# Two groups of heads in one bank of sums, and hypernetwork blocks turned with neighbouring columns

**Profiler page.** One profiled execution on the slowest core, in us unless ns is written; L12 is line 12 of the kernel. 1 busy time (PEld: TensorE's weight loads), 2 busy tenths in 40 slices (PEclk: granted clock), 3 DMA queues, 4 the chain that ended last, 5 costly groups with the idle time before them and its releaser, 6 DMA issues.

```text
span 194.2 us, 3682 instructions
## 1 busy us (share of the span) xinstructions
PE 176.4 (91%) x1217; PEld 86.6 (45%) x1217; DVE 147.8 (76%) x274; ACT 135.9 (70%) x304; POOL 57.1 (29%) x153
## 2 busy tenths in 40 slices
PE   0599989999999999999999999999999999999940
PEld 0133756554433245343343434455456756745520
DVE  2794648997667999899999989559845723499984
ACT  3032485989779678888889889676655366688891
POOL 8998100177210111111122011108201041011662
PEclk9999999999999999999999999999999999999995
DMA  5999606795998000000000000000000000000002
GB/s 168 371 389 327 211 36 212 255 238 155 281 244 186 7 3 2 3 2 3 5 2 2 5 2 3 6 2 3 0 0 2 3 0 0 0 0 0 5 0 110
DMA packets 7821, 15.74 MB, mean 81 GB/s; under 512 B 1210, under 2 KB 3194, under 8 KB 7546
## 3 DMA queue, kind: packets, MB, share of 16 engines
q1 hardware_dynamic: 7536, 15.37, 26.1%
q0 software_dynamic: 256, 0.13, 0.3%
q10 hardware_dynamic: 10, 0.00, 0.0%
HBM read 10.68 MB, written 4.72 MB: 79 GB/s over the span
## 4 chain that ended last, share of the span: by engine, by line
PE 75%; DVE 10%; ACT 6%; DMA 3%; issue 3%; POOL 1%; DVEq 0%; POOLq 0%; ACTq 0%
PE bank L774 15%; PE bank L744 13%; PE bank L732 7%; PE bank L1007 7%; PE bank L856 6%; PE bank L545 4%; DMA small_w<-in_L_cond_ffn_beta_w 3%; PE bank L981 3%; DVE maxes L1510 2%; PE bank L755 2%; PE bank L827 2%; PE bank L656 2%; PE bank L634 1%; ACT spare L1145 1%; PE bank L759 1%
## 5 line engine op out<-in xcount | busy, mean ns | idle before, releaser
L1510 DVE TENSOR_REDUCE maxes<-bank 128x2 f32<-128x1024 f32 x64 | 77.0, 1222 | 9.6 <-PE bank L732 9.3
L1289 ACT ACTIVATE probs<-bank 128x512 f32<-128x512 f32 x128 | 68.8, 599 | 14.7 <-PE bank L744 11.6
L744 PE MATMUL bank<-Qst,Kst 64*128 64x512 f32 x128 | 43.8, 465 | 0.0
L732 PE MATMUL bank<-Kst,Qst 64*128 64x512 f32 x128 | 39.7, 450 | 0.9 <-DVE maxes L1510 0.8
L774 PE MATMUL bank<-probs,Vst 128*32 128x256 f32 (+1 forms) x408 | 38.1, 445 | 0.1
L744 PEld LDWEIGHTS bank<-Qst,Kst 64*128 64x128 f32 x128 | 18.9, 183 | 25.2 <-ACT probs L1289 16.6
L416 POOL CAST max_split<-maxes 128x8 fp32r<-128x8 f32 x16 | 3.1, 191 | 56.0 <-DVE maxes L1510 56.0
L732 PEld LDWEIGHTS bank<-Kst,Qst 64*128 64x128 f32 x128 | 16.0, 184 | 6.3 <-DVE maxes L1510 5.2
L424 POOL COPY Vst<-spare 128x36 f32<-128x36 f32 x32 | 6.6, 220 | 30.3 <-PE bank L774 30.3
L774 PEld LDWEIGHTS bank<-probs,Vst 128*32 128x32 f32 x408 | 8.1, 107 | 15.7 <-ACT probs L1289 8.9
L1007 PE MATMUL bank<-up_T,hT 128*128 128x512 f32 x32 | 14.9, 599 | 0.0
(11 more groups left out here) (209 smaller groups left out, 270.6 us busy)
## 6 DMA issues: line engine op xcount, KB each, us to landing
hyper<-in_L_cond_Wdd SPq DMA_DIRECT2D x4, 512.0 KB, 5.8
hyper<-in_L_cond_Wdu SPq DMA_DIRECT2D x4, 512.0 KB, 9.2
kept_rows<-Qst SPq DMA_DIRECT2D x8, 256.0 KB, 3.7
kept_rows<-hyper SPq DMA_DIRECT2D x8, 256.0 KB, 3.2
Qst<-kept_rows SPq DMA_DIRECT2D x2, 512.0 KB, 8.3
Kst<-kept_rows SPq DMA_DIRECT2D x2, 512.0 KB, 9.3
Qst<-kept_rows SPq DMA_DIRECT2D x2, 320.0 KB, 4.3
Kst<-kept_rows SPq DMA_DIRECT2D x2, 320.0 KB, 6.1
```

Source lines behind the costliest of these rows:

```text
L732: mm = pe.matmul(S_BUF[n % 2][:, i * L:(i + 1) * L], Qst[at:at + SEP, pair, t * P:(t + 1) * P], Kst[at:at + SEP, pair, :], start=True, sto ...
L744: pe.matmul(ring_bank(key), Kst[at:at + SEP, pair, c * P:(c + 1) * P], Qst[at:at + SEP, pair, :], start=True, stop=True).then_inc(S["ring_ ...
L1289: act.activation(probs[:, c % 2, j, :], ring_bank(("e", g, c, j)), ACT.Exp, scale=ATTN_SCALE).then_inc(S["ring_done"], 1)
L1510: dve.tensor_reduce(maxes[:, pair % 2, :, t], S_BUF[n % 2][:, :].rearrange("p (q k) -> p q k", k=L), AX_X, ALU.max).then_inc(S["s_maxed"], 1)
```

**Old kernel.**

| | before |
|---|---|
| median of 3 runs | 196.06 us (195.77 to 196.57) |
| the profiled execution | 196.07 us, span 194.2 us |
| TensorE busy | 176.4 us (91%) |
| VectorE busy | 147.8 us (76%) |
| ScalarE busy | 135.9 us (70%) |
| GpSimd busy | 57.1 us (29%) |
| chain that ended last | TensorE 75%, VectorE 10%, ScalarE 6%, DMA 3% |

**Task.**

```python
# layer 0: weights from the condition h_lang (2 x 32)
dWd = ((h_lang @ Wdd.T + bdd) * DELTA_SCALE).reshape(B, BN, D)   # Wdd: 16384 x 32
dWu = ((h_lang @ Wdu.T + bdu) * DELTA_SCALE).reshape(B, D, BN)
down = relu(einsum('bld,bnd->bln', x, Wd + dWd) + bd)
x = x + einsum('bln,bdn->bld', down, Wu + dWu) + bu
...
# layer 1: attention, 16 heads of 8 columns
attn = softmax(scale * einsum('bnqd,bnkd->bnqk', q, k), axis=-1)
o = einsum('bnqk,bnkd->bnqd', attn, v)
x = x + a_alpha * (o.transpose(0, 2, 1, 3).reshape(b, l, dm) @ W_o.T)
```

**Patch.** The values of two groups are now staged in two buffers, a group's nine columns at column 0 or 16 of the 32 of each head tile, with zeros elsewhere. Two groups sum into one bank, so that the bank is copied after every second group, a tile has two transpositions instead of four, and the normalisation of a tile is one reciprocal and two multiplications instead of one. The hypernetwork's turned blocks are written with the 32 columns of a row of a piece beside each other, where before 32 elements lay between two columns that TensorE reads in turn.

```diff
@@ -39,6 +39,8 @@
 BY_VECTOR = B * NT - 3
 QBUF = 4
 VW = 32
+BG = 2
+VR = VW // BG
 PB = P // C
 PIECES = 4
 QP = D // PIECES
@@ -142,7 +144,7 @@
         key_bias = sb("key_bias", [P, 1])
         Qst = sb("Qst", [P, PAIRS, L], F32R)
         Kst = sb("Kst", [P, PAIRS, L], F32R)
-        Vst = sb("Vst", [P, NT, GH, VW])
+        Vst = sb("Vst", [P, BG, NT, GH, VW])
         probs = sb("probs", [P, 2, GH, L])
         maxes = sb("maxes", [P, 2, 2, NT])
         max_split = sb("max_split", [P, 2, 2, PARTS, NT])
@@ -167,7 +169,7 @@
         parts = Qst[:, FILLED:PAIRS, :].rearrange("p (o i) l -> p o i l", o=2)
         Vaug = spare[:, 6144:6144 + G * NT * GH * (DH + 1)].rearrange("p (g t j c) -> p g t j c", g=G, t=NT, j=GH)
         max_rows = spare[0:2 * PARTS * NT, 7680:7936].rearrange("p (n l) -> p n l", n=2)
-        hyperT = spare[:, :].rearrange("p (w q r) -> p w q r", w=2, r=C)
+        hyperT = spare[:, :].rearrange("p (w k r q) -> p w k r q", w=2, k=PIECES, r=C)
         xT = probs[:, 0, 0:2, :]
         hyper_rows = [probs[:, 0, 2:4, :].rearrange("p s (x q) -> p (s x) q", q=P),
                       hyper[:, 0, 0:2 * L].rearrange("p (x q) -> p x q", q=P)]
@@ -177,7 +179,7 @@
         out_nat = probs[:, 1, 3, :]
 
 
-        OT_sb = hyper[:, 0, :].rearrange("p (g l) -> p g l", g=G)
+        OT_sb = hyper[:, 0, 0:G // BG * L].rearrange("p (g l) -> p g l", g=G // BG)
         silu_s = hyper[:, 1, 0:1024].rearrange("p (r l) -> p r l", r=2)
         gelu_s = hyper[:, 1, 1024:2048].rearrange("p (r l) -> p r l", r=2)
         qk_full = hyper[:, 1, 2048:3072].rearrange("p (o l) -> p o l", o=2)
@@ -392,7 +394,7 @@
             fill_stacks(LAID, FILLED)
             pool.wait_ge(S["hyper_mm"], 2 * PIECES)
             pool.memset(Vaug[:, :, :, :, DH:DH + 1], 1.0).then_inc(S["v_ones"], 1)
-            pool.memset(Vst[:, :, :, :], 0.0).then_inc(S["vst_zero"], 1)
+            pool.memset(Vst[:, :, :, :, :], 0.0).then_inc(S["vst_zero"], 1)
             pool.wait_ge(S["vst_zero"], 1)
 
             def last_scale_and_shift():
@@ -419,9 +421,11 @@
 
             def stage_values(g, kcs=range(NT)):
                 for kc in kcs:
-                    if g:
-                        pool.wait_ge(S["pv_done"], 4 * g - 3 + kc)
-                    pool.tensor_copy(Vst[:, kc, :, 0:DH + 1], Vaug[:, g, kc, :, :]).then_inc(S["v_staged"], 1)
+                    if g >= BG:
+                        before = g - 1 if g == NT else g - BG
+                        pool.wait_ge(S["pv_done"], NT * before + kc + 1)
+                    at = VR * (g % BG)
+                    pool.tensor_copy(Vst[:, g % BG, kc, :, at:at + DH + 1], Vaug[:, g, kc, :, :]).then_inc(S["v_staged"], 1)
 
             pool.wait_ge(S["vst_zero"], 1)
             pool.wait_ge(S["constants_set"], 3)
@@ -539,7 +543,7 @@
             def hyper_product(w, k):
                 pe.wait_ge(S["hyper_turned"], PIECES * w + k + 1)
                 pe.wait_ge(S["block_ready"], PB)
-                turned = hyperT[:, w, QP * k:QP * (k + 1), :].rearrange("p q (x j) -> p j x q", j=4)
+                turned = hyperT[:, w, k].rearrange("p (x j) q -> p j x q", j=4)
                 rows_out = hyper_bank(w, k).rearrange("p (x q) -> p x q", q=2 * QP)
                 for j in range(4):
                     last = pe.matmul(rows_out[C * j:C * (j + 1), :, QP * (k % 2):QP * (k % 2 + 1)], cond_block[:, :],
@@ -765,14 +769,14 @@
                 pe.wait_ge(S["ring_done"], 1 + max(TURN["e", g, c, j] for j in range(GH)))
                 pe.wait_ge(S["v_staged"], 4 * g + c + 1)
                 if c == 0:
-                    if g:
-                        pe.wait_ge(S["ot_evac"], g)
-                    else:
+                    if g and g % BG == 0:
+                        pe.wait_ge(S["ot_evac"], g // BG)
+                    elif g == 0:
                         pe.wait_ge(S["v_evac"], 1)
                 at, end = (0, L) if half is None else (L // 2 * half, L // 2 * (half + 1))
                 for j in range(GH):
-                    mm = pe.matmul(OT_BANK[VW * j:VW * (j + 1), at:end], Vst[:, c, j, :], probs[:, c % 2, j, at:end],
-                                   start=c == 0 and half != 1, stop=c == NT - 1, tile_position=(0, VW * j), skip_group_check=True)
+                    mm = pe.matmul(OT_BANK[VW * j:VW * (j + 1), at:end], Vst[:, g % BG, c, j, :], probs[:, c % 2, j, at:end],
+                                   start=g % BG == 0 and c == 0 and half != 1, stop=g % BG == BG - 1 and c == NT - 1, tile_position=(0, VW * j), skip_group_check=True)
                 if half != 0:
                     mm.then_inc(S["pv_done"], 1)
 
@@ -823,9 +827,9 @@
                 b, t = divmod(n, NT)
                 if n >= 2:
                     pe.wait_ge(S["o_norm"], n - 1)
-                for hg in range(NT):
+                for hg in range(NT // BG):
                     last = pe.transpose(bank[1 + n % 2][:, hg * P:(hg + 1) * P],
-                                        OT_sb[:, NT * b + hg, t * P:(t + 1) * P], ident[:, :])
+                                        OT_sb[:, NT // BG * b + hg, t * P:(t + 1) * P], ident[:, :])
                 last.then_inc(S["o_tr"], 1)
 
             def normalised_transpose(n):
@@ -852,7 +856,7 @@
                     pe.wait_ge(S["silu_done"], n - 1)
                     pe.wait_ge(S["act_done"], n - 1)
                 elif n == 1:
-                    pe.wait_ge(S["ot_evac"], G)
+                    pe.wait_ge(S["ot_evac"], G // BG)
                 pe.matmul(PAIRS[n % 2][s], gate_hiddenT[:, s, m * P:(m + 1) * P], hT[:, b, :],
                           start=True, stop=True).then_inc(S[("gate_mm", "hidden_mm")[s]], 1)
 
@@ -1277,7 +1281,7 @@
 
             def last_group_out():
                 act.wait_ge(S["pv_done"], NT * G)
-                act.activation(OT_sb[:, G - 1, :], OT_BANK, ACT.Copy).then_inc(S["ot_evac"], 1)
+                act.activation(OT_sb[:, G // BG - 1, :], OT_BANK, ACT.Copy).then_inc(S["ot_evac"], 1)
 
             def step(g, beside=None):
                 for c, j in tiles_of(g):
@@ -1402,8 +1406,9 @@
 
             def turn(w, k):
                 dve.wait_ge(ld_hyper[w][k], 16)
-                dve.transpose(hyperT[:, w, QP * k:QP * (k + 1), :].rearrange("p q r -> p (q r)"),
-                              hyper[:, w, QP * C * k:QP * C * (k + 1)]).then_inc(S["hyper_turned"], 1)
+                dve.transpose(hyperT[:, w, k].rearrange("p r q -> p q r"),
+                              hyper[:, w, QP * C * k:QP * C * (k + 1)].rearrange("p (q c) -> p q c", c=C)
+                              ).then_inc(S["hyper_turned"], 1)
 
             def l0_weights():
                 dve.wait_ge(S["l0_out"], 1)
@@ -1510,8 +1515,8 @@
                 dve.tensor_reduce(maxes[:, pair % 2, :, t], S_BUF[n % 2][:, :].rearrange("p (q k) -> p q k", k=L), AX_X,
                                   ALU.max).then_inc(S["s_maxed"], 1)
 
-            def group_out(g):
-                dve.wait_ge(S["pv_done"], NT * (g + 1))
+            def groups_out(g):
+                dve.wait_ge(S["pv_done"], NT * BG * (g + 1))
                 dve.tensor_copy(OT_sb[:, g, :], OT_BANK).then_inc(S["ot_evac"], 1)
 
             for n in range(8 * G):
@@ -1520,21 +1525,24 @@
                     conditioned_columns(1)
                     first_root(1)
                 at, beyond = divmod(n - UNITS_AHEAD, 8)
-                if beyond == 1 and at >= 2:
-                    group_out(at - 1)
-                elif n == 18:
-                    group_out(0)
+                if beyond == 1 and at >= BG and at % BG == 0:
+                    groups_out(at // BG - 1)
 
 
             def attention_norm(n):
                 b, t = divmod(n, NT)
-                tile = bank[1 + n % 2].rearrange("p (h r) -> p h r", r=VW)
+                tile = bank[1 + n % 2][:, 0:H * VR].rearrange("p (h r) -> p h r", r=VR)
                 dve.wait_ge(S["o_tr"], n + 1)
                 dve.reciprocal(rinv[:, n % 2, :], tile[:, :, DH]).then_inc(S["o_rinv"], 1)
                 dve.wait_ge(S["o_rinv"], n + 1)
-                dve.tensor_tensor(o_tok[:, b, t, :].rearrange("p (h c) -> p h c", c=DH), tile[:, :, 0:DH],
-                                  rinv[:, n % 2, :].unsqueeze(2).to_broadcast([P, H, DH]), ALU.mult
-                                  ).then_inc(S["o_norm"], 1)
+                half = H // 2
+                for g in range(2):
+                    done = dve.tensor_tensor(
+                        o_tok[:, b, t, g * D // 2:(g + 1) * D // 2].rearrange("p (s j c) -> p j s c", s=BG, c=DH),
+                        tile[:, half * g:half * (g + 1), 0:DH].rearrange("p (j s) c -> p j s c", s=BG),
+                        rinv[:, n % 2, half * g:half * (g + 1)].rearrange("p (j s) -> p j s", s=BG).unsqueeze(3).to_broadcast(
+                            [P, GH, BG, DH]), ALU.mult)
+                done.then_inc(S["o_norm"], 1)
 
             def over_tiles(row):
```

(1 more changed line is left out.)

**Effect.** Change in run time: -0.41%.

The changed kernel takes 195.47 us (median of 18 executions, 194.58 to 196.16) against 196.25 us before (195.66 to 196.66): ratio 0.9959, 95% interval 0.9944 to 0.9974, or 0.8 us. The profiled execution took 194.58 us, the lowest of the 18, so that its trace shows more gain than the median.

A forecast was written before the change was run, and what follows sets the result against it. The prediction took the kernel to be bound by a serial chain mostly on TensorE. Opening 2.2, attention 0.5 and normalisation 1.7 us summed to 4.4 us, so 191.7 us, between 189.4 and 194.6.

The forecast's parts named there:

- 2.2 us from the opening: Opening: hypernetwork products fall from 1.32 to about 0.64 us a piece, saving up to 3.3 us, of which about 2.2 are left.
- 0.5 from attention: Attention: four of eight copies of 0.68 us go, but only those standing in the chain count, about 0.5 us.
- 1.7 from the normalisation: Normalisation: half the transpositions and one 0.69 us copy go, against eight more VectorE operations; net about 1.7 us.
- only copies in the chain would count: Attention: TensorE sets the pace, so of the four copies dropped only those in the chain bring time, about 0.5 us.
- The normalisation's own terms: Normalisation: 16 of 32 transposition matmuls go, 2.1 of 4.3 us; eight more VectorE operations cost at most 2.3 us, half in idle time.
- The turn itself should keep its 1.25 us, although it now writes its columns apart.: Opening, VectorE: transposing a hypernetwork piece was to take 1.25 us as before, despite the strided write.
- The way to the other side: Opening: the strided write slows the turn to twice 1.25 us, eight turns add 10 us, about 204 us; slower given 0.11.
- pieces of 0.64 us from the start: Opening, TensorE: each piece was to take about 0.64 us instead of 1.32, as eight value products of the same 256 columns do.
- the work behind the opening: End of the opening: the turns and the work that has to follow them leave about 2.2 of up to 3.3 us.
- five products behind each other: Opening, TensorE: with shorter pieces the five products behind each other save up to 3.3 us.

**Why the prediction was right about the shared bank and wrong about the opening.**

191.7 us was forecast, 4.4 us less than before; 195.47 was measured, 0.8 less. The sum had three terms: 2.2 us from the opening, where VectorE transposes the hypernetwork's eight pieces in blocks (a "turn" each) and TensorE multiplies them; 0.5 from attention; 1.7 from the normalisation.

**The main cause.** The measured outcome is two effects against each other. The shared bank of sums gains 2.2 us: with it alone the kernel took 194.21 us, against 196.42 before. The new layout of the turned blocks loses 1.2: alone it took 197.58 us. The loss comes with VectorE's turn, which writes its columns 128 bytes apart and took 1.83 us instead of 1.25: with everything else changed and the turn writing contiguously, the kernel took 194.31 us, that is, the loss was gone. In the changed kernel's fastest execution eight turns stand in the chain of waits one behind the other, and the opening ended 0.5 us later and not 2.2 earlier. In the one trace of the layout alone TensorE also ran at about half its rate until about 21 us, and the input x, which follows the opening's last product, was transposed 2.0 us later than before; how the 1.2 us split between the two isn't shown.

**Attention and normalisation: right in sum.** 2.2 us were forecast for the two together, and the shared bank alone brought 2.2. In the traces attention gained 0.6 us beyond the opening's shift (the chain stood 0.12 us ahead of the kernel before at 120 us, after an opening 0.49 us late). All of it came from one place, the copy of the first group's sums at 61.86 us, which had stood in the chain; the other copies before 120 us had not. The forecast had said that only copies in the chain would count. From there to the second batch's feed-forward came 1.7 us more (1.82 us ahead at 154.5), 1.3 of them until the first feed-forward products begin (141.55 us before, 140.10 after). The normalisation's own terms were off to both sides: the transpositions saved 1.7 us of TensorE's busy time and not 2.1, and the eight additional multiplications on VectorE, taken as 2.3 us at most with half of it in idle time, brought 0.5 in all, since each half took 0.22 us where a whole one had taken 0.29. That the sum came out at 1.7 is in part luck.

**The step that failed: "The turn itself should keep its 1.25 us, although it now writes its columns apart."** It did not: it took 1.83 us. Writing contiguously again, with everything else changed, brought it back to 1.25 us; writing at a distance of 16 bytes took 1.91 us. So it is the strided write, not the neighbouring read or the work beside it, and the smallest distance that was tried costs already all of it. Both slow writes also step through the blocks in more than one dimension, where the contiguous one has a single run; no run separates that from the distance. The way to the other side that the prediction named, a turn slowed to twice its time, was this one; it came at 1.5 times, but at a far smaller price than its 10 us. Eight turns took 4.7 us more, and only 0.5 of that reached the opening's end in the changed kernel's fastest execution, because in the kernel before VectorE had gaps between its turns and was done with the last one at 16.46 us, 3.35 before TensorE was done with its products. The Trainium skill's page "SBUF — State Buffer", section "Specifications (TRN2)", says that memory lines are 16 bytes and that each crossing to a new one is paid for; the trace agrees, for both distances leave every write on a line of its own, and both took about 1.5 times as long. On TensorE's side the rows show a price too: 1.32 us for a piece read 128 bytes apart, 0.64 for runs of four or of 32 columns.

**A second step, hidden in the first: pieces of 0.64 us from the start.** The prediction took the products' duration from the middle of attention, where TensorE has no pause. In the opening TensorE ran at about half its rate at first: with the turn written contiguously, the first pieces took 1.08 us and eight transpositions 1.97 us at their first place, against 1.09 later. That kernel took 194.31 us, no less than the shared bank alone: of the 2.2 us forecast for the opening nothing came, though the turn kept its 1.25 us. What the pieces gained, the other work between them lost: three groups of small products and transpositions took 1.03, 1.86 and 1.97 us, which in the kernel before took 0.61, 1.05 and 1.09, together 2.1 us more. With 25 products that nobody reads added to keep TensorE busy from 2.3 us on, the pieces took 0.64 us at once and x was transposed 1.2 us earlier, so the rate does depend on what TensorE did before. The kernel then took 193.41 us (0.9845 of before against 0.9896 without, with intervals that just overlap). In the kernel before, the slow strided products kept TensorE occupied for 2.64 of the 3 us from 6 to 9 us (2.16 with the contiguous turn), and the small transpositions at 9.55 us already ran at the full rate (0.61 us for four; 1.04 in the changed kernel). So a part of what the strided read cost was hidden. The Trainium skill's page "TensorE: Matmul & The Clock Gate", section "What's actually happening", says that TensorE's clock is 1.2 GHz by default and that activity releases it to 2.4; the durations agree with two levels of this kind, while the granted clock in the profile reads 1.00, the upper level, throughout the opening.

**A third: the work behind the opening.** Even with the turn at 1.25 us and the pieces at 0.64, the kernel by the medians came out only 0.8 us below the shared bank alone (0.9845 against 0.9884), not 2.2; the forecast had taken 1.1 us off its bound for what has to follow. Of the 1.3 us by which x was transposed earlier than in the kernel before, TensorE then spent 0.76 us waiting for a weight matrix, whose transfer may start only when the last product has read the turned blocks, and which landed at about 24.0 us as before. The bound of 3.3 us for "five products behind each other" doesn't come out of the trace either: between the last turn's end at 16.46 us and the last product's at 19.81 lie fewer than three pieces (two from 15.60 us, one from 18.49) and 0.6 us of transpositions.

**What stays open.** The changed kernel's executions spread over 1.6 us. The trace of its fastest shows TensorE at the full rate from 12.3 us on, while the one trace of the new layout alone, whose products and turns begin the opening almost alike, shows half the rate until about 21 us and x transposed 1.5 us later. What decides this from one execution to the next isn't shown. That the spread is this difference was argued, and borne out by five of six executions of the changed kernel with the 25 products added, which lie within 0.2 us; the sixth is not explained. At the end of the kernel 0.4 us of what had been gained is missing (1.82 us ahead at 154.5 us, 1.40 at the last operation). 0.3 of it is one pause of VectorE at 186.4 us for which the profile shows nothing that it waits for; the kernel with the shared bank alone has it too, the kernel before has not. No run followed that up.

**What to carry to other kernels.**

A layout change moves the stride from the reader to the writer, and the writer's price has to be known before the reader's is taken off: here 128 bytes between columns cost TensorE a factor of two (1.32 us against 0.64) and VectorE a factor of 1.5 (1.83 against 1.25), and the eight turns' additional 4.7 us took up more than VectorE had been ahead. Where a gain is to come from shorter matmuls in an opening that waits for other engines, take the durations from that opening: here TensorE ran the same pieces in 1.08 us at the start and in 0.64 later. And what the opening hands on has to be looked at too, since a transfer that starts at its end can take the gain. And a change of two parts is worth running as two, since one here gave 2.2 us and the other took over half of it back.

**What the runs showed that was not expected.**

The granted clock was no evidence of TensorE's rate in the opening: in the kernel with the contiguous turn it reads 1.00 from 15 to 17 us, where eight transpositions take 1.97 us, and 1.00 again from 18 to 21 us, where eight of the same shape take 1.09. A write at a distance of 16 bytes costs VectorE's turn as much as one of 128 (1.91 and 1.83 us against 1.25), whereas reading runs of 16 bytes costs TensorE nothing (0.64 us a piece, as with runs of 128 bytes). And 25 products that nobody reads brought the end of an opening 1.2 us forward, and by the medians made two kernels faster (0.9896 to 0.9845, 0.9959 to 0.9927), by amounts that the intervals leave uncertain.
